# Products one scan later, first states ahead of step 3's arguments, and a normalisation in two halves

### What does this kernel compute?

```python
# attention slot: a selective state-space layer (16 states, 256 channels)
x = silu(conv(in_proj(ctx)) + conv_b)
dt = softplus(dt_proj(dt_low) + dt_proj_b);  A = -exp(A_log)
def step(state, inp):
    d, b, c, u = inp
    state = state * exp(d[..., None] * A) + (d * u)[..., None] * b[:, None, :]
    return state, einsum('bdn,bn->bd', state, c)
y = (y + D * u) * silu(layernorm(x_in))
x1 = x_in + tanh(g_xattn) * y
# feed-forward slot: 32 experts of 96 units, top 8 of them for each token
t = layernorm(x1);  w = masked softmax of the top 8 router logits
g = einsum('th,eih->tei', t, w_gate);  u = einsum('th,eih->tei', t, w_up)
out = x1 + tanh(g_ffn) * einsum('tei,ehi->th', silu(g) * u * w[:, :, None], w_down)
```

### What was edited?

- VectorE: in the loop over the steps the product of step s-1 now follows the scan of step s and stands ahead of the drive of step s+2; the last two products follow the last scan.
- TensorE: `states(1)` ahead of `both_exponents(3)`, and `c_rows` behind the states and arguments of its step.
- ScalarE: `full_decay(1, 1)` ahead of the two `tail` activations, and `hist_decay(3)` behind `own_decay(4)` and `own_decay(5)`.
- GpSimd: both diagonals of step 7 behind `leave_first`.
- The normalisation is written in two halves of 128 columns, and each transpose waits for its own half only.
- TensorE no longer clears `O` with a product of zeros; the first product of `down(0)` starts the bank.

```diff
--- before.py
+++ after.py
@@ -395,10 +395,9 @@
             pool.wait_ge(later_in, 16)
             nc.gpsimd.tensor_tensor(diagD[:, :, :], ident[:, :].unsqueeze(1).to_broadcast([P, H, P]),
                                     c2("D").unsqueeze(2).to_broadcast([P, H, P]), ALU.mult).then_inc(diagD_ready, 1)
-            diagonal(7, 0)
             pool.wait_ge(duT_kept, 1)
             leave_first()
-            diagonal(7, 1)
+            diagonals(7)
             leave_both(2)
             split_low_half(0, 0, 0)
             leave_both(3)
@@ -498,11 +497,11 @@
             act.wait_ge(dtT_psum, 1)
             nc.scalar.activation(dtT[:, :], pdtT, ACT.Copy).then_inc(dtT_kept, 1)
             full_decay(1, 0)
+            full_decay(1, 1)
             act.wait_ge(tail_psum, 1)
             for h in range(H):
                 nc.scalar.activation(tail[:, h, :], ptail[:, h * T:(h + 1) * T], ACT.Identity,
                                      bias=dt[:, h, T:T + 1]).then_inc(tail_ready, 1)
-            full_decay(1, 1)
             cut(1)
             act.wait_ge(duT_psum, 1)
             nc.scalar.activation(duT[:, :], pduT, ACT.Copy).then_inc(duT_kept, 1)
@@ -555,9 +554,9 @@
             own_decay(3)
             hist_decay(2)
             split_high_half(0, 0)
-            hist_decay(3)
             own_decay(4)
             own_decay(5)
+            hist_decay(3)
             split_high_half(0, 1)
             hist_decay(4)
             own_decay(6)
@@ -626,7 +625,7 @@
 
             silu(0)
             silu(1)
-            act.wait_ge(xn_ready, 1)
+            act.wait_ge(xn_ready, H)
             nc.scalar.activation(x2[:, :], xp, ACT.Copy).then_inc(x2_kept, 1)
             split_high(6)
             silu(2)
@@ -767,13 +766,12 @@
             drive(2)
             for s in range(1, STEPS):
                 scan(s)
+                if s > 1:
+                    product(s - 1)
                 if s + 2 < STEPS:
                     drive(s + 2)
-                if s < STEPS - 1:
-                    product(s)
-                else:
-                    for k in range(PAIR):
-                        product(s, k, 1)
+            for k in range(PAIR):
+                product(STEPS - 1, k, 1)
 
             dve.wait_ge(y_added, STEPS)
             dve.wait_ge(szT_ready, 1)
@@ -787,8 +785,9 @@
             nc.vector.bn_aggr(mv2[:, :], st2[:, :]).then_inc(x_mean, 1)
             dve.wait_ge(x_mean, 1)
             dve.wait_ge(x_rstd, 1)
-            nc.vector.tensor_scalar(xn[:, :], xp, mv2[:, 0:1], rs2[:, 0:1], ALU.subtract,
-                                    ALU.mult).then_inc(xn_ready, 1)
+            for k in range(H):
+                nc.vector.tensor_scalar(xn[:, k * P:(k + 1) * P], xp[:, k * P:(k + 1) * P], mv2[:, 0:1], rs2[:, 0:1],
+                                        ALU.subtract, ALU.mult).then_inc(xn_ready, 1)
 
             dve.wait_ge(xnT_psum, 2)
             nc.vector.tensor_copy(xhi[:, 1, :], pxT(1)).then_inc(xhi1_ready, 1)
@@ -996,8 +995,8 @@
             c_rows(0)
             both_exponents(2)
             b_rows(1)
+            states(1)
             both_exponents(3)
-            states(1)
 
             mm(Y, zeros[:, :].to_broadcast([P, P]), zeros[:, :].to_broadcast([P, DI]), start=True, stop=True,
                skip_group_check=True)
@@ -1009,8 +1008,6 @@
             for s in range(1, STEPS):
                 if s >= STEPS - 4:
                     keep_pace(FILL_STEP if s == STEPS - 3 else FILL_STEP // 2)
-                if s in (2, 4, 6):
-                    c_rows(s // 2)
                 if s + 1 < STEPS:
                     states(s + 1)
                 if s in (1, 3):
@@ -1023,6 +1020,8 @@
                     for h in range(H):
                         ins = nc.tensor.transpose(pszT[:, h * P:(h + 1) * P], sz[:, h, :], ident[:, :])
                     ins.then_inc(szT_psum, 1)
+                if s in (2, 4, 6):
+                    c_rows(s // 2)
                 add_products(s - 1)
                 if s >= STEPS - 3:
                     keep_pace(FILL_STEP)
@@ -1038,8 +1037,8 @@
             pe.wait_ge(x_log, 1)
             keep_awake(4, FILL_NORM)
 
-            pe.wait_ge(xn_ready, 1)
             for k in range(H):
+                pe.wait_ge(xn_ready, k + 1)
                 nc.tensor.transpose(pxT(k), xn[:, k * P:(k + 1) * P], ident[:, :]).then_inc(xnT_psum, 1)
 
             def logits():
@@ -1088,8 +1087,6 @@
 
                 pe.wait_ge(we_ready, 1)
                 nc.tensor.transpose(weT, we[:, :, :].rearrange("p e q -> p (e q)"), ident[:, :]).then_inc(weT_psum, 1)
-                mm(O, zeros[:, :].to_broadcast([P, P]), zeros[:, :].to_broadcast([P, DI]), start=True, stop=True,
-                   skip_group_check=True)
 
             def down(c):
 
@@ -1097,8 +1094,8 @@
                     pe.wait_ge(h_done, c + 1)
                     pe.wait_ge(wd_in[0], 16)
                     for i in range(CM):
-                        ins = mm(O, hh[:, c, i * P:(i + 1) * P], wd[:, c * CM + i, :], start=False, stop=True,
-                                 skip_group_check=True)
+                        ins = mm(O, hh[:, c, i * P:(i + 1) * P], wd[:, c * CM + i, :], start=(c == i == 0),
+                                 stop=True, skip_group_check=True)
                     ins.then_inc(down_done, 1)
                     return
                 pe.wait_ge(hT_kept, c - WHOLE + 1)
```

### What does the profiler show before the change?

One profiled execution on the slowest core, in us unless ns is written; L12 is line 12 of the kernel. 1 busy time (PEld: TensorE's weight loads), 2 busy tenths in 40 slices (PEclk: granted clock), 3 DMA queues, 4 the chain that ended last, 5 costly groups with the idle time before them and its releaser, 6 DMA issues.

```text
span 70.2 us, 1694 instructions; the slowest of 8 cores (69.5 to 70.3 us)
## 1 busy us (share of the span) xinstructions
PE 64.3 (92%) x605; PEld 53.3 (76%) x607; DVE 46.2 (66%) x90; ACT 51.5 (73%) x112; POOL 58.3 (83%) x67
## 2 busy tenths in 40 slices
PE   4999889869999999999999969999999999999930
PEld 1368458546898999999895229999899999999820
DVE  4118993897969999999996565539553538264720
ACT  3367489888999699999999987995084956574200
POOL 2039995789999999999679999999999999999200
PEclk9999999999999999999999999999999999999999
DMA  0989999999989999999820000000000000000002
GB/s 2 217 142 243 279 343 294 350 340 329 299 305 393 335 361 336 301 319 348 327 104 0 0 0 0 0 9 0 0 0 0 9 0 0 0 0 9 0 0 75
DMA packets 2584, 10.65 MB, mean 152 GB/s; under 512 B 520, under 2 KB 1032, under 8 KB 2320
## 3 DMA queue, kind: packets, MB, share of 16 engines
q1 hardware_dynamic: 2432, 10.52, 47.1%
q10 hardware_dynamic: 144, 0.02, 0.2%
HBM read 10.41 MB, written 0.13 MB: 150 GB/s over the span
## 4 chain that ended last, share of the span: by engine, by line
PE 55%; ACT 29%; DVE 8%; issue 4%; POOL 0%; ACTq 0%; DVEq 0%; POOLq 0%
PE ps L1076 15%; ACT dA L519 8%; PE ps L1110 8%; PE ps L1083 8%; PE ps L855 6%; PE ps L951 4%; PE ps L1100 4%; ACT early L536 3%; PE ps L966 3%; ACT ET L513 2%; DVE ch L664 2%; DVE ch L668 2%; ACT ET L530 2%; ACT early L530 2%; ACT L451 2%
## 5 line engine op out<-in xcount | busy, mean ns | idle before, releaser
L328 POOL TENSOR_TENSOR diagA<-ident,Aneg 128x256 f32<-128x256 f32 x14 | 8.2, 612 | 3.6 <-DVE Aneg L656 3.6
L825 DVE TENSOR_TENSOR softplus<-softplus,ps 128x384 f32<-128x384 f32 x8 | 4.4, 552 | 8.8 <-ACT softplus L619 7.1
L855 PE MATMUL ps<-zeros 128*128 128x512 bf16 x24 | 8.4, 464 | 1.1 <-POOL zeros L309 0.9
L519 ACT ACTIVATE dA<-dt,Aneg 128x127 f32<-128x127 f32 x28 | 8.9, 395 | 0.0
L744 DVE TENSOR_TENSOR_SCAN X<-dA,ps 128x512 f32<-128x512 f32 x7 | 8.5, 1216 | 0.5 <-PE ps L966 0.5
L619 ACT ACTIVATE softplus<-ps 128x384 f32<-128x384 f32 x8 | 3.8, 491 | 6.6 <-PE ps L1083 6.5
L370 POOL TENSOR_TENSOR ET<-ET,duT 128x512 f32<-128x512 f32 x6 | 7.6, 1275 | 0.1
L387 POOL TENSOR_TENSOR early<-wgu,early 128x384 f16<-128x384 f32 x8 | 7.2, 916 | 0.0
L966 PEld LDWEIGHTS ps<-Bh,ET 128*128 128x128 f32 x56 | 6.9, 192 | 0.2 <-issue 0.2
L1076 PE MATMUL ps<-xhi,early 128*128 128x128 f16 x96 | 6.7, 219 | 0.3 <-ACT xhi L609 0.3
L966 PE MATMUL ps<-Bh,ET 128*128 128x1 f32 x56 | 6.9, 244 | 0.0
(11 more groups left out here) (158 smaller groups left out, 165.0 us busy)
## 6 DMA issues: line engine op xcount, KB each, us to landing
wgu<-w_gu SPq DMA_DIRECT2D x8, 768.0 KB, 17.6
wd<-w_dn SPq DMA_DIRECT2D x2, 1536.0 KB, 19.5
pk<-first SPq DMA_DIRECT2D x1, 257.5 KB, 3.1
xzs<-xz SPq DMA_DIRECT2D x1, 256.0 KB, 4.5
pk<-later SPq DMA_DIRECT2D x1, 193.0 KB, 5.1
xrs<-xr SPq DMA_DIRECT2D x1, 128.0 KB, 15.7
out<-softplus SPq DMA_DIRECT2D x1, 128.0 KB, 1.9
ident<-eye SPq DMA_DIRECT2D x1, 64.0 KB, 3.0
```

The lines of the kernel that those rows point to most:

```text
L328: nc.gpsimd.tensor_tensor(diagA[:, h, i:i + PAIR, :], ident[:, :].unsqueeze(1).to_broadcast([P, PAIR, P]), Aneg[:, h * NS + PAIR * s:h * N ...
L519: ins = nc.scalar.activation(dA[:, n - PAIR, h, 1:], dt[:, h, T + 1:], ACT.Exp, scale=Aneg[:, h * NS + n:h * NS + n + 1])
L855: ins = mm(ps[:, bank, :], zeros[:, :].to_broadcast([P, P]), zeros[:, :].to_broadcast([P, 512]), start=True, stop=True, skip_group_check=True)
```

### What were the times without the change?

| what | us |
|---|---|
| median time of three runs | 72.05 |
| profiled execution, its own time | 72.08 |
| its span, slowest core (all cores 69.5 to 70.3) | 70.3 |
| TensorE busy | 64.3 |
| GpSimd busy | 58.3 |
| ScalarE busy | 51.5 |
| VectorE busy | 46.2 |
| the normalisation `xn` on VectorE, start and length | 40.52, 0.54 |

### What did the forecast say?

ScalarE was taken to decide when the last steps run; later products left 0.15 to 0.2 us of delay, against about 0.2 and 0.11 us given back. Sum -0.1 to -0.2 us: 71.9 us forecast, range 71.3 to 72.4 us.

### Did it help?

Run time went up by 1.3%.

The changed kernel took 73.00 us (median of 20 runs) against 72.05 us before (20 runs). The ratio is 1.0128, with a 95% interval of 1.0111 to 1.0144: slower by 1.3%. The profiled execution took 73.01 us with a span of 71.2 us.

A forecast was written before the change was run, and what follows sets the result against it.

The forecast's parts named there:

- The early gain: VectorE around steps 1 to 3: less waiting and hand-over gain 0.8 to 1.2 us, which does not arrive at the end.
- ScalarE's list stays where it was: Middle of the scans: TensorE's states(2) and arguments come no sooner, an estimated 0.1 us later, leaving ScalarE's list in place.
- the other side: Strongest way to a slower kernel: VectorE's early gain lost, ScalarE's wait grows, GpSimd's step 2 product 0.6 us later: 72.6 us.
- the halves of the normalisation: After the variance, near the end: the halved normalisation gives back about 0.2 us.
- the dropped product of zeros: In the TensorE-bound part: no longer clearing with a product of zeros gives back 0.11 us.
- The products end 0.3 to 0.4 us later: VectorE's end: step 6's product adds 0.61 us behind the last scan; 0.19 us slack and 0.1 us hand-over come off.
- what follows the last product: From VectorE's last product to ScalarE's variance: 0.15 to 0.2 us of the products' delay remain.
- The slack before the variance: ScalarE took the variance up at 40.00 us, about 0.2 us after it was there, absorbing part of the delay.

### Why was the prediction wrong?

**The outcome and its main cause.** The kernel became 1.3% slower (ratio 1.0128, 1.0111 to 1.0144; 73.00 us after 72.05 us), and the forecast was 71.9 us, with 72.4 us as the upper bound. The main cause is the new order of VectorE's loop, which puts step 6's product behind the last scan: on cores at full clock the last product ended 0.46 us later, and the gating behind it came another 0.44 us later, as four filler products of TensorE (products of zeros that only keep it busy) now stood in the path. With that order and the place of `c_rows` on TensorE (the products that spread the rows of C) put back, and every other part of the change kept, the ratio to the kernel before was 1.0002 (0.9984 to 1.0020). With these two parts alone in the kernel before it was 1.0108 (1.0045 to 1.0171). No run separates the two; that the 0.46 and the 0.44 us come from the loop's order is read from the traces.

**The early gain and where it ends: right.** The prediction put VectorE's gain around the first steps at 0.8 to 1.2 us; the first scan with state started at 20.12 instead of 20.95 us. It also said that none of this reaches the end, as ScalarE's decays set the pace from step 3 on. The last scan started at 35.70 instead of 35.63 us, right behind the decays that it reads.

**ScalarE's list stays where it was: off by some 0.2 us.** The prediction allowed TensorE's arguments 0.1 us of delay, from GpSimd's two diagonals ahead of step 2's product. Measured, that product started at 20.28 instead of 20.00 us and the fourth history decay at 23.92 instead of 23.64 us. This was the way in which the prediction saw the time end on the other side, and it is real but small: with all of the change but the reordered products and `c_rows` in place, ScalarE took the variance up at 40.20 instead of 39.92 us, and the halves of the normalisation and the dropped product of zeros paid for it.

**The products end 0.3 to 0.4 us later: nearly right, in part because errors offset each other.** It was 0.46 us on a core that entered the scans at the same time (37.70 to 38.16): 0.07 us from the later scan, 0.57 us for three products in 1.32 us instead of two in 0.75 us, less 0.18 us of hand-over from scan to product (1.32 to 1.14 us). The prediction had taken off 0.19 us because the last scan would follow ScalarE's last decays without slack. It did (35.67 to 35.70 us), but those decays ended 0.23 us later themselves, so the scan was no earlier. The product and the hand-over were 0.12 us cheaper together than forecast (0.57 for 0.61 us, 0.18 for 0.1 us).

**The step that failed: what follows the last product.** The prediction passed the delay of the products on to the gating unchanged, let 0.2 us of it vanish in ScalarE's slack before the variance, and kept 0.15 to 0.2 us. It read VectorE's list and ScalarE's list there, and not TensorE's, which lies between. In TensorE's list stand step 6's addition, four filler products and then the last addition. Before, step 6's product was there at the latest by 35.7 us, so its addition started under the last scan (36.51 us) and the four fillers ran under the last product. Now the addition starts at 37.55 us, when that product comes, the fillers cost another 0.44 us behind it, and the last addition, whose data had been ready at 38.16 us, starts at 38.65 us in the chain. The gating begins 0.97 instead of 0.53 us after the last product. In a kernel with four more fillers further ahead, around the products that make step 7's starting state, taking these four out brought the 0.53 us back, and the ratio went from 1.0103 to 1.0015.

**The slack before the variance: 0.06 us, not 0.2 us.** The prediction took it from the chain, which has ScalarE's row for the variance at 40.00 us. The timeline of core 3 before has the variance ready at 39.81 us and ScalarE on it 0.11 us later:

```profile
39.63 0.18 DVE L787 BATCH_NORM_AGGREGATE mv<-st 128x2 f32<-128x6 f32 x1
...
39.92 0.28 ACT L603 ACTIVATE lv<-mv,eps 128x1 f32<-128x1 f32 x1
```

From the gating to the normalisation only 0.06 us came back (2.31 to 2.25 us), and from the normalisation in two halves to the first expert product 0.13 us (1.38 to 1.25 us) where 0.2 us was forecast. Full-clock cores thus lose 0.46 + 0.44 us, get back 0.19 us up to the first expert product and 0.11 us behind it, from the dropped product of zeros (26.00 to 25.89 us), as forecast: 0.60 us in all. The five runs of the changed kernel in which no core's clock fell took 72.47 to 72.68 us, 0.4 to 0.6 us above the median before.

**The term that was missing: the clock of TensorE.** Nothing in the prediction spoke of it, as it had been full throughout before. With `c_rows(3)` moved behind the single-column products of step 7's starting state, TensorE goes from its fillers straight into these, stands idle for 0.2 us waiting for GpSimd's `sz`, and on some cores the granted clock is at its lower level, 1.2 GHz, from about 35 us to 38.4 us. There the gating starts 1.97 instead of 0.97 us after the last product, 1.0 us more. In the three traces that show it (the changed kernel twice, and the two reordered parts alone), it hit five cores, all of which had entered the scans early (first dt at 12.39 to 12.82 us, where many stand at 12.97 us), though not every early core, so that the span of the slowest core grew by about 0.5 us only (71.2 us, and 70.7 us on the slowest core at full clock). In all fifteen runs of the changed kernel with such a core it was the slowest one; their median is 73.09 us, that of the five others 72.65 us. The page "TensorE: Matmul & The Clock Gate" of the Trainium skill (section "What's actually happening") says that the monitor behind the gate runs freely and does not start anew with a kernel; that one order of work meets the lower clock on some cores and in some runs only agrees with it. Four fillers around step 7's single-column products kept every core above 0.99 in the eighteen runs compared of the two kernels that had them, which ties the fall to this thin stretch; `c_rows` put back alone was not run.

**What stays open.** The same fillers did not lower the time (72.97 and 72.93 us), and in the profiled runs with them the slowest core was one at full clock whose first load had landed late; why there are such cores with the fillers is not known. How much of the 0.95 us the clock carries is therefore not settled: between nothing and the 0.44 us (73.09 - 72.65) by which the medians of the changed kernel's runs with and without such a core differ. The 0.60 us on full-clock cores does not depend on it.

### What carries over to other kernels?

An operation moved to the far side of the last long one fills no gap any more, it is added to the end: defer work in a loop only up to the last round, and check what the final rounds look like. When a result comes later, read the list of the engine that consumes it; fillers that were free while the engine waited are in the path once its input is late, here for 0.44 us. And a move that takes products out of a thin stretch of TensorE can go with a lower clock on some cores, as here on one to three of the eight in three runs out of four, so look at the granted clock of every core, not only at that of one.

### What did the runs show of the hardware?

- VectorE hands over at a price: in the changed kernel the drive that waited for its own engine's scan started 1.35 us after the scan's start (20.12 to 21.47), the product that had nothing to wait for 1.14 us after it (22.82 to 23.96). A drive that did not wait for the scan ahead of it stood at 1.14 us as well (17.40 to 18.54 in the kernel before), and a product that did at 1.32 us. The page "VectorE: DVE Perf Modes" of the Trainium skill (section "The DRAIN you can't avoid") reports a chain of copies in which a semaphore after each cost nothing extra. For scans, this trace shows about 0.2 us for a wait on the instruction just before, and the measurement decides here.
- The granted clock fell to its lower level while the profile shows TensorE busy for 0.82 us of 1.00 us (34 to 35 us on core 6, mostly single-column products), with one idle stretch of 0.18 us. On core 3 of the same execution the same work, and a stretch from 37 to 38 us in which TensorE was busy for only 0.59 of 1.00 us, went by at the full clock. On core 6 it rose again in the additions and fillers at 38.4 us. What exactly the gate counts, these runs don't show.
- The path from the first dt to the first expert product was the same on all cores of one kernel and one clock to 0.07 us (28.94 to 28.99 us before, 29.66 us on every full-clock core after, 30.66 us on both cores with the lower clock). The spread of the spans comes from how early each core entered, and from the clock.
